# Two token tiles at a time with Strassen's seven products in an attention and mixture-of-experts kernel

## What was changed

In tiles 10 to 15 two neighbouring tiles are worked on together. The activations of the two tiles are the two block rows of a matrix, the halves of the 512-long contraction its block columns; the weights' block rows are the same halves, their block columns gate and up. Four products' worth of blocks (two tiles x gate and up) are then got from seven block products (`p1` to `p7`, six matmuls each), in Winograd's form of Strassen's scheme. This is done for the shared part and for expert pairs 0 to 2; pair 3 stays as it was.

- Four sums of weight blocks per chunk pair are made on VectorE in tiles 3 to 8 from weights loaded again (`make_unit`), split into f16 halves on ScalarE and VectorE (`hi_unit`, `lo_unit`), stored to DRAM, and read back in tiles 9 to 15 through a ring of six buffers (`load_unit`). 
- Four sums of activation blocks per pair of tiles are made on VectorE (`sums`), split, and turned by DMA.
- Partial results are carried between products: `seed` copies a PSUM bank into another, `keep_s5` and `keep_sw` copy PSUM to SBUF on ScalarE, `add_up_a` and `add_up_b` add on VectorE.
- Gate and up of a chunk pair now share one scale, and all scales leave room for the sums (the norm's gain is 2 to the 9th, not the 10th).
- The context of batches 2 and 3 is quantised in tiles 4 to 8 (before: tiles 4 to 6 and 8 to 10) and is scaled on ScalarE, not on GpSimd. Tile 9 holds the attention of tiles 10 and 11. `x_qT` and `both_scale` have two buffers.
- At the end the last two tiles are reordered: the down projection of tile 14 stands beside the last one of tile 15.

The core of the diff:

```diff
...
+        MAKE_LATE, MADE_LATE = {3: 0, 4: 1, 6: 2, 7: 3}, {4: 0, 5: 1, 7: 2, 8: 3}
+        MAKE_EARLY = {4: 0, 6: 1, 7: 2, 8: 3}
...
+        def units():
+
+
+            out = []
+            for s in range(SUPERS):
+                last = s == SUPERS - 1
+                for g in range(QUADS):
+                    q = QUADS * s + g
+                    before = [(4, q - 1)] if g else []
+                    out += before + [(5, q)] if last and g == QUADS - 1 else [(5, q)] + before
+                    out += [(6, q), (7, q)]
+                out += [(4, QUADS * s + QUADS - 1)]
+            return out
+
+        UNITS = units()
...
+            def load_unit(u):
+
+
+                kind, q = UNITS[u]
+                if u < RING:
+                    sp.wait_ge(t_lo_done, 4 * QUADS)
+                    for i in range(3):
+                        sp.wait_ge(t_stored[i], 16 * out_uses(i, QUADS))
+                else:
+                    was, at = UNITS[u - RING]
+                    sp.wait_ge(P_FULL[was], at + 1)
+                sp.dma_start(pieces[u % RING], t_units[4 * (q % QUADS) + T_OF[kind]]).then_inc(ring_in[u % RING], 16)
+
...
+            def seed(G):
+
+                g, s = G % QUADS, G // QUADS
+                act.wait_ge(p1_full, G + 1)
+                if g == 0:
+                    act.wait_ge(silu_done, (PAIRS + 1) * T0 + 2 * s)
+                elif g == 1:
+                    act.wait_ge(up_read, (PAIRS + 1) * T0 + 2 * s)
+                else:
+                    act.wait_ge(silu_b, G - 1)
+                nc.scalar.copy((gate_ps, up_ps)[G % 2][1][:], gate_ps[0][:]).then_inc(seeded, 1)
+
+            def keep_s5(G):
+                act.wait_ge(p5_full, G + 1)
+                wait_at(act, part_two[1], G - 1)
+                nc.scalar.copy(s5[G % 2], up_ps[0][:]).then_inc(s5_kept, 1)
+
+            def keep_sw(G):
+                act.wait_ge(p6_full, G + 1)
+                wait_at(act, part_two[0], G)
+                nc.scalar.copy(s_w, (gate_ps, up_ps)[G % 2][1][:]).then_inc(sw_kept, 1)
+
+            def silus_a(G):
+                g, s = G % QUADS, G // QUADS
+                act.wait_ge(p2_full, G + 1)
+                wait_at(act, part_two[0], G)
+                if g == 0:
+                    act.wait_ge(up_read, (PAIRS + 1) * T0 + 2 * s - 1)
+                elif s == SUPERS - 1 and g == QUADS - 1:
+                    act.wait_ge(up_read, use(LAST - 1, PAIRS - 1) + 1)
+                n = chunk(g - 1)
+                nc.scalar.activation(silu[:, 0, :], gate_ps[0][:], ACT.Silu, scale=w_back[:, n:n + 1]
+                                     ).then_inc(silu_a, 1)
+
+            def silus_b(G):
+                g, s = G % QUADS, G // QUADS
+                act.wait_ge(p4_full, G + 1)
+                wait_at(act, part_two[1], G)
+                if g == 0:
+                    act.wait_ge(up_read, (PAIRS + 1) * T0 + 2 * s)
+                n = chunk(g - 1)
+                nc.scalar.activation(silu[:, 1, :], (gate_ps, up_ps)[G % 2][1][:], ACT.Silu, scale=w_back[:, n:n + 1]
+                                     ).then_inc(silu_b, 1)
+
...
+            def product(ps, s, left, right, start, done):
+
+                m = 0
+                for k in range(HK):
+                    for a, w in HI_LO:
+                        mm = nc.tensor.matmul(ps[:], left(s, a, k), right(w, k), start=start and m == 0, stop=m == 3 * HK - 1,
+                                              skip_group_check=not start)
+                        m += 1
+                mm.then_inc(done, 1)
+
+            def a11(s, h, k):
+                return zT_of(T0 + 2 * s, h)[:, k, :]
+
+            def a12(s, h, k):
+                return zT_of(T0 + 2 * s, h)[:, HK + k, :]
+
+            def a22(s, h, k):
+                return zT_of(T0 + 2 * s + 1, h)[:, HK + k, :]
+
...
+            def p1(G):
+                g, s = G % QUADS, G // QUADS
+                if g == 0:
+                    for h in (HI, LO):
+                        pe.wait_ge(zT_in[h], 16 * (T0 + 2 * s - 1))
+                    pe.wait_ge(silu_done, (PAIRS + 1) * T0 + 2 * s - 1)
+                else:
+                    pe.wait_ge(silu_a, G)
+                if s == SUPERS - 1 and g == QUADS - 1:
+                    pe.wait_ge(silu_done, use(LAST - 1, PAIRS - 1) + 1)
+                product(gate_ps[0], s, a11, weight_block(chunk(g - 1), 0), True, p1_full)
+
+            def p5(G):
+                g, s = G % QUADS, G // QUADS
+                if g == 0:
+                    for h in (HI, LO):
+                        pe.wait_ge(sumsT_in[h], 16 * (s + 1))
+                    pe.wait_ge(up_read, (PAIRS + 1) * T0 + 2 * s - 1)
+                else:
+                    pe.wait_ge(up_a_sum, G)
+                if s == SUPERS - 1 and g == QUADS - 1:
+                    pe.wait_ge(up_read, use(LAST - 1, PAIRS - 1) + 1)
+                product(up_ps[0], s, left_sum(0), unit(5, G), True, p5_full)
+
+            def p6(G):
+                pe.wait_ge(seeded, G + 1)
+                product((gate_ps, up_ps)[G % 2][1], G // QUADS, left_sum(2), unit(6, G), False, p6_full)
+
+            def p2(G):
+                pe.wait_ge(seeded, G + 1)
+                product(gate_ps[0], G // QUADS, a12, weight_block(chunk(G % QUADS - 1), 1), False, p2_full)
+
+            def p3(G):
+                pe.wait_ge(s5_kept, G + 1)
+                product(up_ps[0], G // QUADS, left_sum(3), weight_block(chunk(G % QUADS - 1) + 1, 1), False, p3_full)
+
+            def p7(G):
+                pe.wait_ge(sw_kept, G + 1)
+                product((gate_ps, up_ps)[G % 2][1], G // QUADS, left_sum(1), unit(7, G), False, p7_full)
+
+            def p4(G):
+                g, s = G % QUADS, G // QUADS
+                if g == 0:
+                    for h in (HI, LO):
+                        pe.wait_ge(zT_in[h], 16 * (T0 + 2 * s))
+                pe.wait_ge(up_b_sum, G + 1)
+                product((gate_ps, up_ps)[G % 2][1], s, a22, unit(4, G), False, p4_full)
+
...
+            for s in range(SUPERS):
+                a, b, c, d, e, f = (T0 + 2 * s + i for i in (0, 1, 2, 3, -2, -1))
+                front = c < TILES
+                G = QUADS * s
+                p1(G)
+                p5(G)
+                p6(G)
+                route(b)
+                if s > 0:
+                    down(e)
+                p2(G)
+                p3(G)
+                p7(G)
+
+                p1(G + 1)
+                turn_weight(a)
+                p5(G + 1)
+                coefs(a)
+                down(f)
+                turn_weight(b)
+                p4(G)
+                p6(G + 1)
+                coefs(b)
                 if front:
-                    pair(t, 3, third)
-            half_pair(0)
-            shared_down()
+                    attend(c, 0)
+                p2(G + 1)
+                if front:
+                    attend(c, 1)
+                p3(G + 1)
+                p7(G + 1)
+
+                p1(G + 2)
+                if front:
+                    attend(c, 2)
+                p5(G + 2)
+                if front:
+                    attend(c, 3)
+                p4(G + 1)
+                p6(G + 2)
+                if front:
+                    attend(d, 0)
+                p2(G + 2)
+                if front:
+                    attend(d, 1)
+                p3(G + 2)
+                p7(G + 2)
+
+                if front:
+                    p1(G + 3)
+                    attend(d, 2)
+                    p5(G + 3)
+                    attend(d, 3)
+                    p4(G + 2)
+                    p6(G + 3)
+                    p2(G + 3)
+                    p3(G + 3)
+                    p7(G + 3)
+                    plain(a, 0)
+                    p4(G + 3)
+                    route(c)
+                    plain(a, 1)
+                    plain(b, 0)
+                    plain(b, 1)
+                else:
+                    shared_down()
+                    plain(a, 0)
+                    p4(G + 2)
+                    plain(a, 1)
+                    p1(G + 3)
+                    p5(G + 3)
+                    p6(G + 3)
+                    p2(G + 3)
+                    p3(G + 3)
+                    p7(G + 3)
+                    half_pair(0, lambda: p4(G + 3))
...
+            def make_unit(q, j):
+
+
+                half = HK * CW
+                gate, up = stage[0], stage[1]
+                b11, b21, b12, b22 = gate[:, 0:half], gate[:, half:], up[:, 0:half], up[:, half:]
+                for i in range(2):
+                    dve.wait_ge(t_in[i], 16 * (q + 1))
+                wait_at(dve, t_made, 4 * q + j)
+                if j == 0:
+                    nc.vector.tensor_tensor(b11, b12, b11, ALU.subtract).then_inc(t_made, 1)
+                elif j == 1:
+                    nc.vector.tensor_tensor(b12, b22, b12, ALU.subtract).then_inc(t_made, 1)
+                elif j == 2:
```

(173 more changed lines are left out.)

749 lines of the change are left out of this document (561 added, 188 removed).

## The program it belongs to

```python
x = x + xattn(layernorm(x), ctx)      # both sides rounded to fp8 in blocks of 128, einsum over 512
xt = layernorm(x).reshape(T, H)       # T = 2048 tokens, H = 512
probs = softmax(xt @ w_router); topk_p, topk_idx = top_k(probs, 4)
gate = (xt @ w_gate).reshape(T, 8, 256)
up = (xt @ w_up).reshape(T, 8, 256)
basis = silu(gate) * up
mixed = einsum('tek,tki->tei', mix[topk_idx], basis)    # mix: 128 experts as mixtures of 8 bases
out = einsum('teh,te->th', mixed @ w_down, topk_w * expert_scale[topk_idx])
out = out + silu(xt @ shared_w_gate) * (xt @ shared_w_up) @ shared_w_down   # 512 wide
x = x + out
```

## Where the time went without the edit

| what | value |
| --- | --- |
| median of 3 runs | 575.49 us (574.93 to 575.61) |
| the profiled execution | 575.0 us |
| its span | 573.2 us |
| TensorE (PE) busy | 533.3 us, 93% |
| VectorE (DVE) busy | 397.1 us, 69% |
| ScalarE (ACT) busy | 235.5 us, 41% |
| GpSimd (POOL) busy | 202.3 us, 35% |
| granted TensorE clock | 1.00 of full speed |

### One profiled run, no edit

One profiled execution on the slowest core, in us unless ns is written; L12 is line 12 of the kernel. 1 busy time (PEld: TensorE's weight loads), 2 busy tenths in 40 slices (PEclk: granted clock), 3 DMA queues, 4 the chain that ended last, 5 costly groups with the idle time before them and its releaser, 6 DMA issues.

```text
span 573.2 us, 7855 instructions
## 1 busy us (share of the span) xinstructions
PE 533.3 (93%) x2576; PEld 254.2 (44%) x2576; DVE 397.1 (69%) x1123; ACT 235.5 (41%) x345; POOL 202.3 (35%) x236
## 2 busy tenths in 40 slices
PE   0269999989899999999999999999999999999997
PEld 0134444434444444444444444444444444444445
DVE  6998899898875777777574777776664747463322
ACT  4679886427243342433333332423234333423210
POOL 2521153626714134735314134735223141311111
PEclk9999999999999999999999999999999999999999
DMA  8724522022423123222123211223211301111110
GB/s 280 288 92 146 184 92 34 14 48 59 68 58 109 30 48 82 56 55 55 42 52 101 53 42 28 56 55 56 55 38 28 65 27 31 46 27 38 29 38 18
DMA packets 68184, 39.05 MB, mean 68 GB/s; under 512 B 55216, under 2 KB 55984, under 8 KB 68144
## 3 DMA queue, kind: packets, MB, share of 16 engines
q1 hardware_dynamic: 68144, 38.56, 25.8%
HBM read 21.24 MB, written 4.19 MB: 44 GB/s over the span
## 4 chain that ended last, share of the span: by engine, by line
PE 70%; DVE 9%; POOL 3%; issue 3%; ACT 2%; DMA 1%; SPq 1%; DVEq 0%; POOLq 0%; ACTq 0%
PE up L1032 28%; PE gate L1032 28%; PE even L1062 9%; DVE x L1307 2%; PE odd L1014 1%; DVE gate_up L1524 1%; PE even L954 1%; PE odd L954 1%; DVE down_lo L1524 1%; DVE part L1399 1%; DVE ctx_m L1229 1%; ACT down_hi L677 0%; POOL ctx_q L565 0%; POOL hid L603 0%; DVE hid L1391 0%
## 5 line engine op out<-in xcount | busy, mean ns | idle before, releaser
L1032 PE MATMUL gate<-gate_up,zT_hi 128*128 128x512 f16 x592 | 176.1, 379 | 0.4 <-ACT silu L746 0.4
L1032 PE MATMUL up<-gate_up,zT_hi 128*128 128x512 f16 x592 | 176.1, 379 | 0.0
L746 ACT ACTIVATE silu<-gate,w_back 128x512 f32<-128x512 f32 x74 | 50.6, 685 | 183.0 <-PE gate L1032 182.4
L1032 PE MATMUL up<-gate_up,zT_lo 128*128 128x512 f16 x296 | 112.2, 379 | 0.0
L1032 PE MATMUL gate<-gate_up,zT_lo 128*128 128x512 f16 x296 | 112.2, 379 | 0.0
L1032 PEld LDWEIGHTS gate<-gate_up,zT_hi 128*128 128x128 f16 x592 | 57.8, 100 | 66.1 <-ACT silu L746 0.9
L1399 DVE SCALAR_TENSOR_TENSOR part<-up,coef,silu 128x256 f32<-128x256 f32 x126 | 55.0, 478 | 44.0 <-PE up L1032 39.3
L1032 PEld LDWEIGHTS up<-gate_up,zT_hi 128*128 128x128 f16 x592 | 57.1, 98 | 63.3
L606 POOL TENSOR_TENSOR hid<-hid,part 128x256 f32<-128x256 f32 x47 | 34.5, 733 | 133.5 <-DVE part L1399 133.4
L590 POOL TENSOR_TENSOR gain<-var,minus_half 128x1 f32<-128x1 f32 x16 | 8.8, 548 | 130.6 <-DVE neg_mean L1321 130.6
L1032 PEld LDWEIGHTS up<-gate_up,zT_lo 128*128 128x128 f16 x296 | 29.0, 98 | 34.9
(11 more groups left out here) (211 smaller groups left out, 816.1 us busy)
## 6 DMA issues: line engine op xcount, KB each, us to landing
ctx_in<-in_ctx SPq DMA_DIRECT2D x16, 256.0 KB, 4.0
x_in<-in_x SPq DMA_DIRECT2D x16, 256.0 KB, 2.9
out<-y_out SPq DMA_DIRECT2D x15, 256.0 KB, 2.2
stage<-in_L_ffn_w_gate SPq DMA_DIRECT2D x2, 1024.0 KB, 7.9
stage<-in_L_ffn_w_up SPq DMA_DIRECT2D x2, 1024.0 KB, 5.0
stage<-in_L_ffn_shared_w_gate SPq DMA_DIRECT2D x1, 1024.0 KB, 8.1
stage<-in_L_ffn_shared_w_up SPq DMA_DIRECT2D x1, 1024.0 KB, 9.1
ctx_qT<-in_L_ffn_w_up SPq DMA_DIRECT2D x1, 1024.0 KB, 12.7
```

What stands on the lines that cost most here:

```text
L746: nc.scalar.activation(silu[:, k % 2, :], gate_ps[k % 2][:], ACT.Silu, scale=w_back[:, n:n + 1] if t else 1.0 / LN_GAIN).then_inc(silu_don ...
L1032: mm = nc.tensor.matmul(ps[:], zT[a][:, t % 2, kc, :], wgu[:, n - 1 + i, w, kc, :], start=(m == 0), stop=(m == 3 * KC - 1))
```

## Forecast, written ahead of the run

TensorE was taken as the bound, with work only to be removed: 575.5 - 15.5 (matmuls) + 3 (VectorE's load, tiles 3 to 8) + 3 (stalls, tiles 10 to 15) = 566.0 us, range 560.0 to 577.0 us.

## Measured

Run time went up by 10.3%.

| what | before | changed |
| --- | --- | --- |
| median of 4 runs | 575.21 us (574.54 to 575.61) | 634.54 us (631.87 to 635.55) |
| ratio | | 1.103 (95% interval 1.099 to 1.106) |
| the profiled execution | 575.0 us, span 573.2 us | 635.19 us, span 633.4 us |
| TensorE (PE) busy | 533.3 us, 93% | 539.4 us, 85%, with 72 instructions fewer |
| VectorE (DVE) busy | 397.1 us, 69% | 465.4 us, 73% |

The account below looks back on a forecast made before the run.

Parts of the forecast that it names:

- The count of matmuls: Tiles 10 to 15: 42 matmuls instead of 48 per chunk pair and two tiles; 72 fewer, 15.5 us, all on the path.
- stalls of 3 us there: Tiles 10 to 15: 0.25 us lost in each of the 12 chunk pairs, 3 us.
- The seeds and kept sums, the tight links that I feared: Tiles 10 to 15: each seed or sum has one to three products of 1.3 us to be done, behind other queued work.
- Over about 190 us its load goes from 67% to some 93% ... I expect about 3 us lost.: Tiles 3 to 8: VectorE gets 42 us of sums and some 8 us of context work; TensorE's waits cost 3 us.
- The loads ... fit beside a DMA share near 0.2.: Tiles 10 to 15: loads of stored weight sums, about 8.4 MB per pair of tiles, fit; no time added.
- The context work drawn forward: Tiles 3 to 8: adds some 8 us to VectorE's load, off TensorE.
- The rival named: VectorE stretches six tiles by 2 us, short products lose 0.6 us per chunk pair: 579.0 us; slower by over 0.2%: 0.18.

## Review

### Why the prediction was wrong

**The main cause of the measured outcome.** The change removes 72 matmuls, and pays for them in tiles 3 to 9, where it gives VectorE 44.7 us more work, the sums of weights and their low halves. TensorE had no slack there (190.3 us busy of 191.4 us in tiles 3 to 8), and it came to wait for the attention steps that stand behind these sums in VectorE's queue. With all of the making of the sums left out, the kernel took 590.7 us in place of 634.5 us, so the sums cost 43.8 us. With the sums on the engines and none of their transfers it took 618.9 us: 28.2 us of these come from the work on VectorE and ScalarE alone. No run parts these two, but the trace points to VectorE: ScalarE was busy less than half of the time, VectorE waited for it only 0.4 us, and the largest group of TensorE's waits there (17.1 us in five) ended with VectorE's attention steps. The transfers alone cost 0.1 us (590.8 us). Both together cost 15.5 us more than their sum. The trace shows how, though no run proves it alone: a late sum holds SyncE's queue, and with it the 2 MB of weights and the transposes of z behind it, for which TensorE waited 14.7 us in three places. These are single runs, and ahead of the router of tile 4, where most of them have the same instructions, they differ by up to 4.9 us. Counted from there on the sums cost 43.5 us: 33.1 us the engines' part, 1.7 us the transfers and 8.7 us both together.

**The count of matmuls** (72 fewer, 15.5 us) held; the trace has 72 fewer (2,504 for 2,576). Of these 15.5 us the stage of tiles 10 to 15 shows 6.2 us, as 192.1 us in place of 198.3 us. I gave stalls of 3 us there; they were about 9 us. A steady pair of tiles took 60.1 us in place of 63.1 us, not 58.0 us, with 1.4 us of it in waits for ScalarE's copy of the routing weights and at the down projection behind it; the first pair waits another 2.1 us for a sum of VectorE's and 1.3 us at its start, and the last pair has 3.2 us of waits at the kernel's end. The seeds and kept sums, the tight links that I feared, hold hardly anything up: VectorE is at 46.9 us of 60.1 us, 78%, where I had said 81%.

**"Over about 190 us its load goes from 67% to some 93% ... I expect about 3 us lost."** This is the step that failed: VectorE's added work was priced at 3 us of TensorE's time, and it cost 28.2 us without any transfer. The load was sized somewhat too low: the sums were put at 42 us (32 operations of 1.35 us are 43.2 us) and came to some 45 us, the context work at 8 us and it came to 9.1 us, and VectorE had 134.9 us to do in tiles 3 to 8 before the change, not the 129 us read from three windows. Measured together that was 190.0 us or 99% of the 191.4 us that TensorE needs, not 93%. But the price was wrong at the predicted load too: with each sum half as wide VectorE was at 90%, and the kernel without transfers still lost 12.6 us. First, the mean over six tiles hid that the sums are bunched: VectorE's work in the stretch of tile 7 was 38.8 us and in that of tile 8 35.8 us, for 32 us of matmuls. Second, VectorE couldn't use all of the rest of a tile: the attention steps, the norm, z, the router and the coefficients follow each other through four engines, and the sums came out as delay in both places of its queue that were tried. In one such place two low halves, 2.47 us, stand right ahead of the attention steps for which TensorE waits 2.40 us. With part of the sums moved behind the norm the kernel took 616.0 us in place of 618.9 us. With each sum half as wide it took 603.3 us, so that the loss fell from 28.2 to 12.6 us, and it nearly vanished only in the stretch of tile 4, with 26.3 us of work. By these runs the first 27.0 us of VectorE's time added in these tiles cost 0.47 us each, the next 17.7 us 0.88 us each. Whether an even spread over tiles 3 to 8 would be cheaper wasn't tried, and stays open.

**"The loads ... fit beside a DMA share near 0.2."** Right for the bytes, wrong in what was asked. Transfers cost by their place in SyncE's queue. Six ring loads, 3 MB, issued just ahead of the transpose of x for tile 11 held TensorE for 7.05 us. Putting them behind the transposes took the kernel without sums from 590.7 to 581.5 us; 7.2 us of this stand in tile 9 itself, and some 4 us lie ahead of tile 4's router, which the edit doesn't touch. The Trainium skill says in "DMA: Bandwidth & Descriptors", section "Queues, rings and completion order", that each DMA engine takes the descriptors of one ring in ring order; this trace agrees, with 9.0 us from issue to use behind the loads and 2.7 us without. And putting the sums' later stores and loads behind the transposes too gave 652.6 us, since VectorE and ScalarE then waited for the weights.

**The context work drawn forward** was counted only as 8 us on VectorE, and nothing for TensorE's waits for it. In the kernel without sums the last batch is loaded and its maxima are taken in the same tile, and that stretch grew from 31.6 to 36.9 us; no run puts only this back, so the 5 us are read from the traces.

**The clock** was not in the sum at all. It was granted in full all through the kernel before. In the changed one the mean is 0.968, since behind many waits it falls for a time to its lower level (1.2 GHz), where matmuls are issued at about half their pace: six took 2.42 us in place of 1.46 us behind a wait of 2.40 us of VectorE's attention steps. TensorE's waits of 0.5 us and more, from 100 us on, sum to 58.7 us in the changed kernel and to 5.7 us in the one before; the tiles 3 to 9 hold 46 us of them and took 64.6 us longer, so that a wait costs its length and up to 0.4 times as much again.

**The rival named** (VectorE falls behind and stretches six tiles by 2 us, 12 us in all, and the short products lose 7 us: 579.0 us) had the right mechanism and under half of its size: VectorE's and ScalarE's part alone was 28.2 us.

Of the 60.2 us by which the span grew, 5.6 us lie ahead of tile 4's router. Of the 54.6 us behind it 43.5 us go with the sums and 5.2 us with the place of the ring loads, both by leaving out or moving them. The kernel that is left is 5.9 us slower than the one before; this is the net of the saved matmuls and of the stalls in tiles 6, 9 and 10 to 15, read from traces only.

### What to carry to other kernels

Where one engine is busy all the time, the others' idle share is no stock to be spent: before adding work to one, sum its work tile by tile, not over the stage, and follow what waits behind it in its queue. Here VectorE at 90% of TensorE's time already cost 12.6 us. A transfer that has time must not be issued ahead of one that has none, and a store that waits for a late result holds up everything behind it. Work that is saved late in a kernel has to be weighed against what is prepared early, at the price of the place where it is prepared.

### What the runs showed of the hardware

- DMA volume and DMA order are different things: some 16 MB more in tiles 2 to 8 changed the time by 0.1 us (by 1.7 us counted from tile 4's router), 3 MB just ahead of one transpose made TensorE wait 7.05 us in place of 0.73 us and its stretch 7.2 us longer.
- The differences of 128 x 1,024 f32 took 1.22 to 1.48 us on VectorE in the mean of each line, about twice the 0.688 us of 512. The Trainium skill says in "VectorE: DVE Perf Modes", section "Mode 2×_2P — use both read ports for one tensor", that an operation of two tensors cannot use both read ports for one; the traces agree, with 0.427 us for a 512-wide f32 operation of one tensor (the mean of 16 on x) against 0.69 us for one of two.
- A wait's length alone doesn't tell whether TensorE comes back at the lower clock: behind 2.40 us of waiting for VectorE six matmuls took 2.42 us, behind 2.35 us one tile later 1.47 us. Behind 0.6 to 0.8 us the pace stayed as it was in every case looked at.
